# Preparing chunks one ahead on GpSimd, moving finished tiles behind the sum on VectorE, and reordering the weight splits

**Trace summary.** The page is one execution under the profiler, slowest core; times in us unless marked ns, Lnnn a source line. Parts: engine busy times, 40 slices in busy tenths (PEclk is TensorE's granted clock), DMA queues, the critical chain, the costliest instruction groups (busy, mean ns, idle before and its releaser), DMA issues.

```text
span 968.3 us, 14739 instructions
## 1 busy us (share of the span) xinstructions
PE 870.7 (90%) x4952; PEld 683.7 (71%) x4953; DVE 613.6 (63%) x1367; ACT 419.0 (43%) x849; POOL 560.5 (58%) x704
## 2 busy tenths in 40 slices
PE   2779998998998999999999998699979999999970
PEld 1557877877877777778768767578857777777760
DVE  5785885885875876876866886688523233233486
ACT  1653553553553553653652641461123333333265
POOL 2358298297297397397397287102257777777243
PEclk9989999999999999999999999799999999999995
DMA  7000000100100100100000040351423233333586
GB/s 252 1 0 2 31 14 1 43 3 1 45 1 1 44 1 2 44 1 1 1 1 2 0 140 1 104 146 44 163 80 105 99 102 103 103 103 103 196 249 206
DMA packets 42073, 61.42 MB, mean 63 GB/s; under 512 B 4808, under 2 KB 32296, under 8 KB 41760
## 3 DMA queue, kind: packets, MB, share of 16 engines
q1 hardware_dynamic: 32123, 37.22, 11.9%
q0 software_dynamic: 7056, 19.28, 6.2%
q10 hardware_dynamic: 2836, 4.18, 1.3%
HBM read 37.60 MB, written 23.07 MB: 63 GB/s over the span
## 4 chain that ended last, share of the span: by engine, by line
PE 39%; POOL 33%; DVE 17%; issue 5%; ACT 4%; DMA 1%; POOLq 0%; SPq 0%; DVEq 0%; ACTq 0%
PE W L770 9%; POOL g_lo L1612 5%; POOL yg L1636 4%; POOL dx L1632 4%; POOL S L1624 3%; PE Y L823 3%; PE O L823 3%; POOL xw L1602 3%; POOL xdt L1596 3%; PE W L490 3%; PE W L492 2%; PE W L491 2%; DVE t L1073 2%; PE O L715 2%; POOL nw L1552 2%
## 5 line engine op out<-in xcount | busy, mean ns | idle before, releaser
L770 PE MATMUL W<-w_s,he_sh 128*128 x300 | 101.4, 460 | 1.7 <-ACT he_sh L1492 1.7
L1669 POOL DMA_INDIRECT xl<-normed_x,gidx x75 | 73.6, 982 | 31.6 <-issue 20.7
L1411 ACT ACTIVATE ygn<-yg 128x512 f32<-128x512 f32 x32 | 20.2, 631 | 164.1 <-POOL yg L1636 164.1
L1028 DVE TENSOR_TENSOR_SCAN mid<-X,ident 128x512 f32<-128x512 f32 x64 | 77.4, 1220 | 21.2 <-PE X L572 21.2
L1683 POOL DMA_INDIRECT routed_y<-ob,sidx x72 | 71.1, 988 | 27.3 <-issue 19.2
L490 PE MATMUL W<-split_h,split_w 128*128 128x512 f32 x176 | 80.9, 460 | 3.3 <-ACT split_h L1357 3.3
L1252 DVE TENSOR_TENSOR he_sh<-he_sh,W 128x176 f32<-128x176 f32 x74 | 25.0, 338 | 87.8 <-ACT he_sh L1483 84.2
L1483 ACT ACTIVATE he_sh<-W 128x176 f32<-128x176 f32 x74 | 23.5, 317 | 117.2 <-PE W L770 117.2
L770 PEld LDWEIGHTS W<-w_s,he_sh 128*128 128x128 f32 x300 | 56.6, 190 | 22.2 <-issue 2.4
L1632 POOL TENSOR_TENSOR dx<-t,dx 128x512 f32<-128x512 f32 x32 | 41.2, 1289 | 53.1 <-DVE t L1073 53.1
L492 PE MATMUL W<-split_h,split_w 128*128 128x512 f32 x176 | 69.9, 397 | 0.0
(11 more groups left out here) (317 smaller groups left out, 2676.6 us busy)
## 6 DMA issues: line engine op xcount, KB each, us to landing
yl<-routed_y SPq DMA_DIRECT2D x32, 256.0 KB, 3.7
xa<-x SPq DMA_DIRECT2D x8, 512.0 KB, 3.9
w_s<-w SPq DMA_DIRECT2D x1, 2816.0 KB, 10.0
mixed_x<-xa SPq DMA_DIRECT2D x5, 512.0 KB, 2.9
xa_rest<-mixed_x SPq DMA_DIRECT2D x5, 512.0 KB, 5.9
shared_y<-yst SPq DMA_DIRECT2D x10, 256.0 KB, 2.1
sl<-shared_y SPq DMA_DIRECT2D x20, 128.0 KB, 4.3
out<-xa_rest SPq DMA_DIRECT2D x20, 128.0 KB, 2.9
```

The costliest lines, as they stand in the source:

```text
L770: mm = pe.matmul(bk[:, 0:w], xT[:, k, :], w12_s[:, k, cols], start=(k == 0), stop=(k == KD - 1))
L1028: dve.tensor_tensor_scan(L[:, h, :], X[(h + 1) % 2][:, :], ident4[:, :, :].rearrange("p c t -> p (c t)"), 0.0, ALU.mult, ALU.add).then_inc ...
L1669: pool.indirect_dma_start(xl[:, n % XL, :], None, xn_dram, column(gidx, min(n, SJ - 1))).then_inc(s_g[n % XL], 16)
```

**Old kernel.**

| what | value |
|---|---|
| median of three runs | 973.77 us |
| profiled execution, its own time | 970.41 us |
| its span | 968.3 us |
| PE busy | 870.7 us (90%) |
| DVE busy | 613.6 us (63%) |
| POOL busy | 560.5 us (58%) |
| ACT busy | 419.0 us (43%) |
| chain that ended last | PE 39%, POOL 33%, DVE 17%, issue 5%, ACT 4% |
| granted clock, mean | 0.977 |

**Task.**

```python
hs = _layernorm(x, ln_w, ln_b)                       # x already normalised once
z, xb, B, C, dt = split(hs @ W_in)                   # 512, 128, 128, 512, 8 columns
dt = softplus(dt + dt_bias); dA = exp(-exp(A_log) * dt)
state = state * dA + (dt * x)[..., None] * B         # one step per token
y = einsum('bhpn,bhn->bhp', state, C) + D * xh
yg = y * silu(z)
yn = yg * rsqrt(mean(yg * yg) + EPS) * norm_w
attn = yn @ W_out
mlp = gelu(hs @ fc1_w + fc1_b) @ fc2_w + fc2_b
x = x + _layernorm(attn + mlp + residual)
# the second layer: a routed MLP of 8 experts with a shared one, not touched
```

**Change tried.** GpSimd prepares only chunk 0 ahead of the low parts of the gelu output, and chunk c + 1 inside chunk c. The scales of the finished block (`second_scales`) go from the middle of those low parts to the last chunk. VectorE ends an older tile (`finish_b`) behind the sum t2 and the masks. In block 0 the order of splits is C, hidden state, z, fc1 (in two halves); the raw fc2 and output weights get memory of their own (later taken by t1, t2, yg, ygn and yn_r), and their low parts are made between the scans and in the first chunk.

```diff
-WEIGHT_SPLITS = 3
+WEIGHT_SPLITS = 4
...
@@ TensorE
             def out_proj(i, c):
...
+                if i == 0 and c == 0:
+                    pe.wait_ge(w2_hi, 2 + DI // P)
+                    pe.wait_ge(w2_lo, KF + DI // P)
...
-                pe.wait_ge(lo_ready, i + WEIGHT_SPLITS + 1)
-                pe.wait_ge(hi_ready, i + WEIGHT_SPLITS + 1)
+                pe.wait_ge(lo_ready, i + WEIGHT_SPLITS + 1 if i > 0 else 2)
+                pe.wait_ge(hi_ready, i + WEIGHT_SPLITS + 1 if i > 0 else 2)
...
-                if i == 0:
-                    pe.wait_ge(w2_hi, KF + DI // P)
-                    pe.wait_ge(w2_lo, KF + DI // P)
...
@@ VectorE
-            for n in range(WEIGHT_SPLITS):
-                dve.wait_ge(*((s_fc1, 16) if n == 2 else (s_win, 48)))
-                split(*weight_splits[n], n)
+            dve.wait_ge(s_win, 48)
+            split(*c_split, 0)
+            dve.wait_ge(hst_ready, 2)
+            split(hsT[:], hs_made, hr, 1)
             take_xbd(0, 0)
             take_xbd(0, 1)
-            dve.wait_ge(hst_ready, 2)
-            dve.wait_ge(hi_ready, WEIGHT_SPLITS)
-            split(hsT[:], hs_made, hr, WEIGHT_SPLITS)
+            split(*z_split, 2)
             take_ct(0, 0)
...
-                if i == 0:
-                    for k in range(KF):
-                        dve.wait_ge(w2_hi, k + 1)
-                        dve.tensor_tensor(fc2_r[:, 1, k, :], fc2_w[:, k, :], fc2_r[:, 0, k, :].bitcast(F32),
-                                          ALU.subtract).then_inc(w2_lo, 1)
-                    for k in range(DI // P):
...
                 for h in range(NH):
...
+                    if i == 0:
+                        dve.wait_ge(w2_hi, 1 + 2 * h // KF)
+                        dve.tensor_tensor(fc2_r[:, 1, h, :], fc2_w[:, h, :], fc2_r[:, 0, h, :].bitcast(F32),
+                                          ALU.subtract).then_inc(w2_lo, 1)
...
-                    if c >= 2:
-                        finish_b(i, c - 2)
                     dve.wait_ge(y_done, i * 4 + c + 1)
                     dve.wait_ge(t1_done, i * 4 + c + 1)
...
                         mask(c + 1, 1)
+                    if i == 0 and c == 0:
+                        for k in range(DI // P):
...
+                    if c >= 2:
+                        finish_b(i, c - 2)
@@ ScalarE
                 for f in range(KF):
-                    if i == 0 and f == 0:
-                        act.wait_ge(w2_lo, KF + DI // P)
...
                 def take_y(c):
+                    if i == 0 and c == 0:
+                        act.wait_ge(w2_lo, KF + DI // P)
@@ GpSimd
                 steps(0)
-                steps(1)
                 for f in range(GF):
...
-                    if f == 1:
-                        second_scales(i, pn.link)
...
                     pool.tensor_tensor(yg[:], dx[:], sz[:, c, :], ALU.mult).then_inc(yg_ready, 1)
-                    if c < 2:
-                        decayed(c + 2)
-                    if c == CH - 1:
+                    if c < CH - 1:
+                        decayed(c + 1)
+                    else:
+                        second_scales(i, pn.link)
                         finish(c - 1)
...
-                    if c < 2:
-                        weighted(c + 2)
+                    if c < CH - 1:
+                        weighted(c + 1)
```

More of the change, by code:

```diff
@@ L157, in build @@
         made = mid[:, NH * P:NH * P + KD * (SPLIT[0] + SPLIT[1])]
-        fc2_w = mid[:, 2 * KF * TB:2 * KF * TB + KF * DM].rearrange("p (k n) -> p k n", k=KF)
-        wout_w = mid[:, 2 * KF * TB + KF * DM:2 * KF * TB + (KF + DI // P) * DM].rearrange("p (k n) -> p k n", k=DI // P)
         two = lambda ap: ap.rearrange("p (k n) -> p k n", k=KD)
@@ L162, in build @@
             (0, DI), (KD * DI, DI - P), (KD * (2 * DI - P), INTER)))
-        weight_splits = [(z_w, two(made[:, 0:KD * DI]), z_r), (c_w, two(made[:, KD * DI:]), c_r),
-                         (fc1_w, two(M[:].rearrange("p a h t -> p (a h t)")), fc1_r)]
+        z_split, c_split = (z_w, two(made[:, 0:KD * DI]), z_r), (c_w, two(made[:, KD * DI:]), c_r)
+        fc1_split = [(fc1_w[:, :, u * TB:(u + 1) * TB], two(M[:, 1 - u].rearrange("p h t -> p (h t)")),
+                      fc1_r[:, :, :, u * TB:(u + 1) * TB]) for u in range(2)]
         hs_made = M[:, 0].rearrange("p h t -> p (h t)").rearrange("p (k n) -> p k n", k=KD)
         S = sa("S", [P, JH, P])
+        with nc.sbuf_tensor("fc2_w", [P, KF, DM], F32) as fc2_w:
+            pass
         t1 = sa("t1", [P, DI])
@@ L171, in build @@
         rr = sa("rr", [P, 4])
+        with nc.sbuf_tensor("wout_w", [P, DI // P, DM], F32) as wout_w:
+            pass
         yn_r = sa("yn_r", [P, 2, DI], F32R)
@@ L534, in _ @@
                 mm.then_inc(bt_done, 1)
+                if i == 0:
+                    pe.wait_ge(lo_ready, 3)
+                    pe.wait_ge(hi_ready, 3)
                 for c in range(CH):
@@ L557, in _ @@
                         mm.then_inc(cum_done, 1)
-                pe.wait_ge(s_fc1, 16)
                 for f in range(KF):
+                    if i == 0 and f % (KF // 2) == 0:
+                        pe.wait_ge(lo_ready, 4 + 2 * f // KF)
+                        pe.wait_ge(hi_ready, 4 + 2 * f // KF)
                     if f < 3:
@@ L623, in _ @@
                         scores(i, c + 1, 1)
+                    if i == 0 and c == 0:
+                        pe.wait_ge(w2_hi, 2)
+                        pe.wait_ge(w2_lo, KF)
                     if c == 0:
@@ L969, in _ @@
                 dve.scalar_tensor_tensor(V[1], V[0], -1.0, V[0], ALU.mult, ALU.min).then_inc(na_ready, 1)
+                if i == 0:
+                    dve.wait_ge(s_fc1, 16)
+                    split(*fc1_split[0], 3)
                 if i > 0:
@@ L990, in _ @@
                 take_ct(i, 3)
+                if i == 0:
+                    dve.wait_ge(hi_ready, 2)
+                    split_made(*fc1_split[1][0:2], 4)
                 dve.wait_ge(da_ready, i + 1)
@@ L997, in _ @@
                 dve.tensor_copy(parts[:, :, 2, :], V[7]).then_inc(parts_ready, 1)
+                if i == 0:
+                    split_low(*fc1_split[1], 4)
                 if i < NB - 1:
@@ L1015, in _ @@
                 second_stats(i)
-                if i == 0:
-                    for k in range(KF):
-                        dve.wait_ge(w2_hi, k + 1)
-                        dve.tensor_tensor(fc2_r[:, 1, k, :], fc2_w[:, k, :], fc2_r[:, 0, k, :].bitcast(F32),
-                                          ALU.subtract).then_inc(w2_lo, 1)
-                    for k in range(DI // P):
-                        dve.wait_ge(w2_hi, KF + k + 1)
-                        dve.scalar_tensor_tensor(wout_r[:, 1, k, :], wout_w[:, k, :], nrw[:, k:k + 1],
-                                                 wout_r[:, 0, k, :].bitcast(F32), ALU.mult, ALU.subtract).then_inc(w2_lo, 1)
                 for h in range(NH):
@@ L1078, in _ @@
                         mask(c + 1, 1)
+                    if i == 0 and c == 0:
+                        for k in range(DI // P):
+                            dve.wait_ge(w2_hi, 3 + k)
+                            dve.scalar_tensor_tensor(wout_r[:, 1, k, :], wout_w[:, k, :], nrw[:, k:k + 1],
+                                                     wout_r[:, 0, k, :].bitcast(F32), ALU.mult, ALU.subtract).then_inc(w2_lo, 1)
+                    if c >= 2:
+                        finish_b(i, c - 2)
                     if c > 0:
@@ L1338, in _ @@
             act.dma_start(fc1_w, fc1.rearrange("(k p) n -> p k n", p=P)).then_inc(s_fc1, 16)
-            act.dma_start(fc2_w, fc2.rearrange("(k p) n -> p k n", p=P)).then_inc(s_fc2, 16)
-            act.dma_start(wout_w, w_out.rearrange("(k p) n -> p k n", p=P)).then_inc(s_wout, 16)
+            act.dma_start(fc2_w[:], fc2.rearrange("(k p) n -> p k n", p=P)).then_inc(s_fc2, 16)
+            act.dma_start(wout_w[:], w_out.rearrange("(k p) n -> p k n", p=P)).then_inc(s_wout, 16)
             act.wait_ge(s_rw, 16)
@@ L1357, in take_high, with take_first @@
                 act.activation(dst, made, ACT.Copy).then_inc(hi_ready, 1)
[L1359 to L1362, removed]
+            take_high(c_split[1], c_r[:, 0], 0)
+            take_high(hs_made, hr[:, 0], 1)
+            take_high(z_split[1], z_r[:, 0], 2)
+            def take_first(u):
+                act.wait_ge(made_ready, 4 + u)
+                act.activation(fc1_split[u][2][:, 0], fc1_split[u][1], ACT.Copy).then_inc(hi_ready, 1)
             for i in range(NB):
@@ L1367, in _ @@
                 act.activation(dtw[:, 13, :, :], dtw[:, 3, :, :], ACT.Ln).then_inc(ln_ready, 1)
+                if i == 0:
+                    take_first(0)
                 act.wait_ge(ct_done, i * 4 + 3)
@@ L1371, in _ @@
                 act.activation(dtw[:, 4, :, :], dtw[:, 12, :, :], ACT.Exp).then_inc(da_ready, 1)
+                if i == 0:
+                    take_first(1)
                 act.wait_ge(bt_done, i + 1)
```

(10 more changed lines are left out.)

**Effect.** The edit cost 1.3% of the run time.

The changed kernel is slower: 985.68 us, median of four runs (983.23 to 988.95), beside 972.94 us before (four runs now; the first three gave 973.77); the ratio is 1.0131, with a 95% interval of 1.0106 to 1.0156. The profiled execution took 983.23 us, its span 981.1 us, at a mean granted clock of 0.966 (0.977 before).

The account below looks back on a forecast made before the run. The prediction took TensorE, its lead lost, to set the pace of chunks 2 and 3 in each block. It summed 973.8 - 5.4 (block 0) + 6.4 (eight chunk loops) = 974.8 us and predicted 974 us, range 963 to 983 us.

Parts of the forecast that it names:

- TensorE loses its lead in chunk 1 and then sets the pace: Chunk loop: xw ends at 148.88 us against TensorE's earlier read at 145.24; TensorE, needing 9.45 us, paces chunks 2 and 3.
- The wait has no other price: Chunk loop, all eight blocks: loss of 0.8 us a block, 6.4 us in all, with no term for slower matmuls.
- Block 0 gains 5.4 us: Block 0: 8 us of low parts leave the chain, some 2.6 us return as fc2 parts stand between scans.
- The scales in front of the last norm cost part of their 1.5 us: Last chunk of each block: scales, about 1.5 us in all, stand before the norm, only part of them hidden.
- The older tile's end frees 1.35 us a chunk, but gives back little: Chunks 2 and 3: finish_b leaves the path, 1.35 us a chunk; last chunk's t2 comes only about 0.3 us earlier.
- the rivals: Other outcomes: 983 us; 968 us if TensorE absorbs the late factors; about 964 us if finish_b's 1.35 us are partly kept.
- The strongest one to slower: TensorE's lost lead costs 1.5 us a block, block 0 gains only 3 us: 983 us; slower by over 0.5%, chance 0.28.

**Why the prediction was wrong.**

The main cause of the slower time is that GpSimd prepares each chunk inside the one ahead, so that TensorE has to wait for the factor xw in every block. With only that undone the kernel took 954.8 us where the changed one took 985.7 and the one before 973. The last scaled tile (ygn) of the first layer lies 13.2 us later than before, and runs with parts of the change undone split this. Each row but the first differs from the one above it in one point; "filled" means that twelve matmuls whose result nobody reads keep TensorE busy in the wait, so that its clock stays full.

| part | last ygn of block 7, us | difference |
|---|---|---|
| before | 606.23 | |
| block 0's order and the older tile's end alone | 578.93 | -27.3 |
| and the scales late | 587.63 | +8.7 |
| and one chunk ahead, wait filled with matmuls | 608.57 | +20.9 |
| the whole change, wait not filled | 619.47 | +10.9 |

These are single executions. The medians of the whole kernel go the same way (-29.8, +11.6, +20.3 and +10.6 us); behind the last ygn the untouched rest of the span took 361.6 to 364.8 us, so differences of up to 3 us between the two series are not the change's.

- *TensorE loses its lead in chunk 1 and then sets the pace.* Right, and it is the main cause. The prediction had the wait itself: xw ends 3.6 us late (3.5 measured), and the increment of the state and the product Y come behind it. It misread TensorE's work: its 9.45 us from one increment to the next read of the state held 0.86 us of wait for ygn, and the same stretch took 8.34 us in the changed kernel. At full clock the changed blocks take 72.8 us, 1.2 us more than before, where 0.8 us had been forecast.
- *The wait has no other price.* This is the step that failed. The sum priced all matmuls behind the wait at their old durations. TensorE stood idle for about 3.5 us, and behind it the granted clock was 0.50 in most blocks: Y took up to 3.68 us instead of 2.00, and the time from the first t2 (the sum that VectorE adds in each chunk) to the second up to 11.2 us instead of 9.1. Filling that wait with twelve matmuls took the kernel from 985.7 to 975.1 us, so the missing term is 10.6 us. With it the forecast of 974.8 us would have been 985.4. That this comes so near the 985.7 measured is in part luck, since two errors of the sum cancel. With the wait filled, the scans of block 0 ended 7.6 us earlier, not 5.4, and the eight chunk loops lost 9.9 us, not 6.4.
- *Block 0 gains 5.4 us.* Mis-sized, too low: in the changed kernel its scans ended 7.8 us earlier. The prediction took 5.69 us over eight as the duration of a low part of the fc2 weights; that merged row holds parts of 0.41 to 1.26 us, median 0.61. Between the scans a part took 0.39 us, and a scan with its part 1.45 us where TensorE needs 1.63 us a step, so that nothing came back.
- *The scales in front of the last norm cost part of their 1.5 us.* Right. With only them put back, a block at full clock took 71.6 instead of 72.8 us, 1.2 us less; 1.0 us of it is TensorE's wait for the last ygn, which is then gone.
- *The older tile's end frees 1.35 us a chunk, but gives back little.* The little is right for the changed kernel, where TensorE sets the pace, but the size was too low. With both moves on GpSimd undone each block took 69.1 us instead of 71.6, and the kernel 943.2 us. Before, the older tile's end brought a wait with it, and t2 had to stand behind both:

```profile
158.41 0.87 DVE L1062 TENSOR_TENSOR S<-S,X 64x256 f32<-64x256 f32 x2 [1.80 <-POOL S L1624]
160.25 0.41 DVE L950 TENSOR_SCALAR o<-o,mv,r 128x256 f32<-128x256 f32 x1 [0.97 <-POOL r L1552]
...
161.62 0.69 DVE L1073 TENSOR_TENSOR t<-t,Y 128x512 f32<-128x512 f32 x1
```

VectorE stood 0.97 us for GpSimd's r and then worked 1.35 us on the older tile, so t2 came 2.3 us after the sum into the state; with the moves on GpSimd undone it follows that sum at once, and the step from the second t2 to the third fell from 10.7 to 8.4 us. The change held a gain of 30 us and paid 42.5 us for it (985.7 less 943.2).

The clock was not among the rivals. The strongest one to slower, 983 us, came near the measured time by another path. It had a lost lead of 1.5 us a block and a gain of only 3 us in block 0; the runs show a loss of 1.2 us a block at full clock, a gain of 7.8 us, and the slow clock as the rest. Yet the trace of before held the sign. In block 0 TensorE waited 6.75 us, and the fc1 matmuls behind that stood 0.43 us apart instead of 0.23, at a granted clock of 0.50 from 54.2 to 57 us:

```profile
54.21 0.61 PE L572 MATMUL X<-partsT,sel_b 128*128 128x512 bf16 x1 [6.75 <-DVE mid L1028]
...
55.05 0.63 PE L491 MATMUL W<-split_h,split_w 128*128 128x512 f32 x1
55.47 0.63 PE L492 MATMUL W<-split_h,split_w 128*128 128x512 f32 x1
```

**What to carry to other kernels.**

When a factor is made one step later, look at what its reader did with the time in between: here a pair of buffers filled two chunks ahead gave TensorE its lead, and the same pair filled one chunk ahead made it wait 3.5 us a block for GpSimd. A new TensorE wait of that size is worth pricing twice, once as a wait and once as slow matmuls behind it (20 and 10.6 us here), and blocks of unequal length in a loop of equal work are the sign to look for. When an operation leaves the path, count with it the wait that stood in front of it. When a change bundles several moves, time each one alone; here the sum hid a gain of 3% under two losses.

**What the runs showed of the hardware that was not expected.**

The same wait does not always bring the clock down: waits of 3.44 to 3.56 us were followed by slow matmuls (Y in 2.97 to 3.68 us instead of 2.00) in six of eight blocks of the changed kernel and in seven of eight when the scales alone were put back early, and in none where twelve extra matmuls left a wait of 0.73 to 1.03 us. Two blocks with equal waits so differ by up to 2.6 us, and with the scales put back early nine runs of one kernel lay 13 us apart (968.94 to 982.21). What decides between the two outcomes was not tried and stays open.
